# Attending both batches of a head pair in one run, ahead of the third step's transposes

## The diff under test

In the third step of a pair both batches of the pair before are attended, one behind the other, and the transposes of that step come behind them; the first step has no attention any more. Each batch has its own half of the context bank, so that one ScalarE copy and one VectorE subtraction of 512 columns, in the fourth step, take the place of two of 256. The last pair keeps its two attentions, copies and splits.

```diff
+            def copy_both_ctx(t):
+                act.wait_ge(s["attended"], t * B + B)
+                nc.scalar.activation(ctxT_hi[:, t, :], bank[CTX_BANK][:, :], ACT.Copy).then_inc(s["ctx_hi"], B)
...
                 if u == 1 and t:
-                    copy_ctx(t - 1, 0)
                     if t < HP - 1:
                         copy_B(t - 1)
...
                 if u == 3 and t:
-                    copy_ctx(t - 1, 1)
+                    copy_both_ctx(t - 1)
                 if u and k >= 3:
                     copy_probT(k - 2)
                 exponentials(k)
...
+            def both_ctx_split_lo(t):
+                hold("ctx_hi", t * B + B)
+                v.tensor_tensor(ctxT_lo[:, t, :], bank[CTX_BANK][:, :], ctxT_hi[:, t, :].bitcast(F32),
+                                ALU.subtract).then_inc(s["ctx_lo"], B)
...
                 if u == 1 and t:
-                    ctx_split_lo(t - 1, 0)
...
                 if u == 3 and t:
-                    ctx_split_lo(t - 1, 1)
+                    both_ctx_split_lo(t - 1)
                 row_max(k)
...
             def attend(t, b):
 
                 hold("probT_copied", t * UNITS + 2 * (b + 1))
-                if t + b:
-                    hold("ctx_lo", t * B + b)
+                if t:
+                    hold("ctx_lo", t * B + (b if t == HP - 1 else 0))
                 else:
                     hold("A_lo_made", EARLY)
                 for c in range(NL):
                     for h in range(2):
-                        last = mm(bank[CTX_BANK][DC * h:DC * h + DC, 0:S], kv[:, b * NL + c, 0, :],
+                        last = mm(bank[CTX_BANK][DC * h:DC * h + DC, b * S:(b + 1) * S], kv[:, b * NL + c, 0, :],
                                   probT[b][h][:, c, :], start=(c == 0), stop=(c == NL - 1))
...
+                if u == 2 and t:
+                    attend(t - 1, 0)
+                    attend(t - 1, 1)
+                if u == 2 and EARLY <= t + 2 < HP:
+                    fold_r(t + 2)
                 if k >= 2:
                     transposes(k - 2)
                 if u == 0 and t:
-                    attend(t - 1, 0)
                     if t < HP - 1:
                         fold_b(t - 1)
...
-                if u == 2 and t:
-                    attend(t - 1, 1)
-                if u == 2 and EARLY <= t + 2 < HP:
-                    fold_r(t + 2)
```

More of the change, by code:

```diff
@@ L411, in copy_ctx @@
                 act.wait_ge(s["attended"], t * B + b + 1)
-                copy(ctxT_hi[:, t, b * S:(b + 1) * S], bank[CTX_BANK][:, 0:S], "ctx_hi")
+                copy(ctxT_hi[:, t, b * S:(b + 1) * S], bank[CTX_BANK][:, b * S:(b + 1) * S], "ctx_hi")
+            def copy_both_ctx(t):
+                act.wait_ge(s["attended"], t * B + B)
+                nc.scalar.activation(ctxT_hi[:, t, :], bank[CTX_BANK][:, :], ACT.Copy).then_inc(s["ctx_hi"], B)
             def first_weights_hi(q):
@@ L576, in ctx_split_lo @@
                 hold("ctx_hi", t * B + b + 1)
-                v.tensor_tensor(ctxT_lo[:, t, b * S:(b + 1) * S], bank[CTX_BANK][:, 0:S],
+                v.tensor_tensor(ctxT_lo[:, t, b * S:(b + 1) * S], bank[CTX_BANK][:, b * S:(b + 1) * S],
                                 ctxT_hi[:, t, b * S:(b + 1) * S].bitcast(F32),
                                 ALU.subtract).then_inc(s["ctx_lo"], 1)
+            def both_ctx_split_lo(t):
+                hold("ctx_hi", t * B + B)
+                v.tensor_tensor(ctxT_lo[:, t, :], bank[CTX_BANK][:, :], ctxT_hi[:, t, :].bitcast(F32),
+                                ALU.subtract).then_inc(s["ctx_lo"], B)
             def fold_lo(f):
```

## The computation

```python
# B=2 batches, S=256 queries, l=512 keys, H=16 heads, width 64
q_hk = (hidden_q @ Wq.T).reshape(b, s, H, K)
q_big = jnp.einsum('bshk,hkq->bshq', q_hk, w_kc_q)
kv_rope = kv_c * cos[None] + _rotate_half(kv_c) * sin[None]
q_r = jnp.einsum('bshq,hqr->bhsr', q_big, W_qr)
k_r = jnp.einsum('bld,hdr->bhlr', kv_rope, W_kr)
scores = jnp.einsum('bhsr,bhlr->bhsl', q_r, k_r)
attn = jax.nn.softmax(scores, axis=-1)
ctx_c = jnp.einsum('bhsl,bld->bhsd', attn, kv_rope)
ctx_lat = jnp.einsum('bhsd,hkd->bshk', ctx_c, w_kc_kv)
out = ctx_lat.reshape(b, s, H * K) @ Wo.T
...
x = x + jnp.tanh(g_xattn[0]) * _L0_xattn_ref(_layernorm(x, axis=-1), ctx_512, ...)
x = x + jnp.tanh(g_ffn[0]) * _L0_ffn_ref(_layernorm(x, axis=-1), ...)
```

## The kernel as it stood

| what | before |
|---|---|
| time, median of 3 runs (lowest to highest) | 298.11 us (297.62 to 298.12) |
| profiled execution, its own time | 297.77 us |
| span of that execution | 296.0 us |
| TensorE (PE) busy | 286.4 us, 97% |
| VectorE (DVE) busy | 228.1 us, 77% |
| ScalarE (ACT) busy | 153.3 us, 52% |
| granted TensorE clock, mean | 0.999 |
| context matmuls (L965) busy | 31.2 us |
| ScalarE copy, 128 x 512 from a bank (L516), mean | 598 ns |
| VectorE subtract-like operation, 128 x 512 with a bank as input (L769), mean | 687 ns |

### One profiled run, no edit

One profiled execution on the slowest core, in us unless ns is written; L12 is line 12 of the kernel. 1 busy time (PEld: TensorE's weight loads), 2 busy tenths in 40 slices (PEclk: granted clock), 3 DMA queues, 4 the chain that ended last, 5 costly groups with the idle time before them and its releaser, 6 DMA issues.

```text
span 296.0 us, 5346 instructions
## 1 busy us (share of the span) xinstructions
PE 286.4 (97%) x1882; PEld 236.0 (80%) x1882; DVE 228.1 (77%) x413; ACT 153.3 (52%) x310; POOL 67.3 (23%) x48
## 2 busy tenths in 40 slices
PE   8998999999999999999999899999999999999995
PEld 3876777777777776788888788888888888888895
DVE  4797696969696969653788978877787878877886
ACT  3586877777777778883555233223322333233310
POOL 1600000000000000240100443454344434443320
PEclk9999999999999999999999999999999999999999
DMA  7940404040301320121010644554455555544102
GB/s 225 308 104 1 128 3 128 2 128 2 128 0 47 128 89 0 28 81 55 0 55 18 189 141 143 170 175 136 150 159 170 138 156 156 177 154 143 43 0 71
DMA packets 14722, 30.56 MB, mean 103 GB/s; under 512 B 2352, under 2 KB 3504, under 8 KB 14704
## 3 DMA queue, kind: packets, MB, share of 16 engines
q1 hardware_dynamic: 14704, 30.32, 33.4%
HBM read 29.66 MB, written 0.66 MB: 102 GB/s over the span
## 4 chain that ended last, share of the span: by engine, by line
PE 86%; DVE 6%; ACT 5%; issue 2%; DVEq 0%
PE twin L1080 30%; PE twin L1131 15%; PE twin L965 9%; PE twin L952 8%; PE twin L937 5%; PE twin L984 4%; PE twin L938 4%; PE twin L905 3%; PE twin L994 2%; ACT prob L402 2%; PE twin L869 2%; PE twin L852 2%; PE twin L885 1%; DVE nmax L645 1%; DVE Q L788 1%
## 5 line engine op out<-in xcount | busy, mean ns | idle before, releaser
L315 POOL TENSOR_TENSOR ffn_lo<-ffn_raw,ffn_hi 128x768 fp32r<-128x768 f32 x33 | 60.9, 1846 | 181.9 <-ACT ffn_hi L351 181.9
L516 ACT ACTIVATE probT<-twin 128x512 f32<-128x512 f32 x32 | 19.1, 598 | 80.5 <-PE twin L1080 80.5
L1080 PE MATMUL twin<-nT_hi,ffn_hi 128*128 128x512 f32 (+1 forms) x144 | 54.5, 378 | 0.0
L1080 PE MATMUL twin<-nT_lo,ffn_hi 128*128 128x512 f32 (+1 forms) x144 | 54.2, 377 | 0.0
L1080 PE MATMUL twin<-nT_hi,ffn_lo 128*128 128x512 f32 (+1 forms) x144 | 54.2, 376 | 0.0
L1131 PE MATMUL twin<-ffn_hi,Q 128*128 128x256 f32 x264 | 51.7, 280 | 0.8 <-DVE Q L790 0.8
L783 DVE TENSOR_TENSOR prob<-probT 128x512 f32<-128x512 f32 x29 | 45.6, 1572 | 2.2
L351 ACT ACTIVATE probT<-twin 128x1024 f32<-128x1024 f32 x32 | 33.0, 1030 | 25.6 <-PE twin L952 25.4
L645 DVE TENSOR_REDUCE nmax<-twin 128x2 f32<-128x1024 f32 x32 | 39.1, 1221 | 8.7 <-PE twin L938 8.0
L402 ACT ACTIVATE prob<-twin,nmax 128x512 f32<-128x512 f32 x64 | 43.4, 689 | 3.3 <-DVE nmax L645 3.3
L1131 PEld LDWEIGHTS twin<-ffn_hi,Q 128*128 128x128 f32 x264 | 42.5, 188 | 2.7 <-DVE Q L790 1.0
(11 more groups left out here) (119 smaller groups left out, 388.9 us busy)
## 6 DMA issues: line engine op xcount, KB each, us to landing
ffn_raw<-in_w_experts SPq DMA_DIRECT2D x33, 384.0 KB, 3.4
probT<-routed SPq DMA_DIRECT2D x60, 128.0 KB, 2.9
raw_a<-in_w_fold_a SPq DMA_DIRECT2D x8, 320.0 KB, 4.5
raw_b<-in_w_fold_b SPq DMA_DIRECT2D x8, 320.0 KB, 3.3
ffn_raw<-in_w_fold_r SPq DMA_DIRECT2D x8, 288.0 KB, 3.9
x_sb<-in_x SPq DMA_DIRECT2D x2, 256.0 KB, 4.1
result<-normed SPq DMA_DIRECT2D x4, 128.0 KB, 1.8
ctx_sb<-in_ctx SPq DMA_DIRECT2D x2, 128.0 KB, 4.6
```

The lines of the kernel that those rows point to most:

```text
L315: nc.gpsimd.tensor_tensor(ffn_lo[slot][:, :], ffn_raw[slot][:, :], ffn_hi[slot][:, :].bitcast(F32), ALU.subtract).then_inc(s["w_lo"], 1)
L1080: last = mm(dst[:, cols], w, y[:, c, cols], start=(n == 0), stop=(n == 3 * NC - 1))
```

## Expected

TensorE was taken to bound the attention stage, nearly without idle time, with no matmul removed. Losses of 13 us at pair borders, 6 us in first steps and 1 us at the end summed to 20 us: 317 us, range 308 to 322.

## On the chip

The edit cost 8.8% of the run time.

| what | before | after |
|---|---|---|
| time, median of 4 runs (lowest to highest) | 297.87 us (297.61 to 298.12) | 323.80 us (323.24 to 325.47) |
| ratio after to before, 95% interval | | 1.0878 (1.0858 to 1.0899) |
| profiled execution, its own time | 297.77 us | 324.04 us |
| span of that execution | 296.0 us | 322.2 us |
| TensorE busy | 286.4 us | 295.3 us |

What follows compares the result with a forecast made beforehand.

Steps and rivals of the forecast that it cites:

- The main cause: Third step: transposes move from 81.04 to about 83.8, so ScalarE's and VectorE's in-order work delays the next pair's fold.
- The border term: Next pair's fold can start at about 89.9, not 87.68: 2.2 us TensorE idle at each of six borders, 13 us.
- The term of the first step: Second step's transposes wait for the copy of the first step's, without the attention between: 0.8 to 1.1 us, seven times, 6 us.
- The end term: At the kernel's end about 1 us more shows, as the projections fill most of the rest.
- saved instructions: On ScalarE and VectorE, about 0.2 and 0.1 us a pair, said to lie inside the waits.

## Afterwards

### Why the prediction was right in direction and too low

The forecast was 317 us in a range of 308 to 322, as 13 us at the pair borders, 6 us in the first and second steps and 1 us at the end. It was slower, as forecast, but 323.8 us, 25.9 us more than before in place of about 19. (The three terms make 20 us, which on 298.1 is 318 and not 317.)

**The main cause holds.** Putting both attentions ahead of the third step's transposes makes these 2.8 us later against the fourth step's scores. ScalarE takes its work in order: their copy, the exponentials, the context copy. VectorE has the split of that copy ahead of the row maximum and the fold copy for which TensorE waits. With TensorE's new order kept and ScalarE's context copy alone moved one step earlier, into its idle time, the kernel took 307.3 us in place of 323.8: nearly two thirds of the loss is this queue, on ScalarE and then on VectorE, with the slow clock that goes with its waits. With the copy and split of both batches merged and both attentions left in their places, the kernel took 298.2 us against 298.1, so the order of the matmuls is the cause. The Trainium skill, page "TensorE: Matmul & The Clock Gate", section "Architectural detail: the array is 16× 32×32, not 1× 128×128", says that ScalarE and VectorE are strictly first in, first out; the trace agrees, as ScalarE idled 3.93 us at the transposes' copy, while the attention that the context copy behind it needed had been done for the last 1.5 us of them (111.84 + 3.67 = 115.51, against 117.01).

**The border term, 2.2 us, was right.** The chain from the transposes to the next pair's fold was put at 6.1 us and took 6.15, against 3.9 of TensorE's own work: 2.3 us.

**The term of the first step, 0.8 to 1.1 us a pair, was right in size but not in its cause.** It was put down to the second step's transposes, which wait for the copy of the first step's. In the trace 0.56 us of it came earlier, ahead of the second step's scores, where the fold into the output weights waits for the low part on VectorE, and only 0.20 us at the transposes. That the size fits is thus in part luck. Moving the first attention alone cost 10 us, a pair growing from 14.98 to 15.95 us. A pair at full clock took 18.11 us after the change, 3.13 more than before; the two terms gave 3.0 to 3.3. Nor do they stand apart as the sum has them: with the first attention put back into the first step and the second left ahead of the transposes, the kernel took 324.0 us, as the fold behind the second attention then waited 0.97 us a pair for the low part of the queries.

**What failed is the step from waits to time: the sum took TensorE's clock as granted in full.** It has no term for a slower clock behind the new waits. The fourth step's scores stand behind all that was moved, in both kernels. Here are the transposes in the fourth step of the first pair (pair 0), ahead of which nothing was moved, and these scores in pairs 1 and 6, before:

```profile
24.73 1.04 PE L952 MATMUL twin<-con,prob 128*128 128x128 f32 x8
...
39.69 0.50 PE L937 MATMUL twin<-K_hi,Q 128*128 128x512 f32 x1
...
113.83 0.50 PE L937 MATMUL twin<-K_hi,Q 128*128 128x512 f32 x1
```

and after:

```profile
25.21 1.04 PE L959 MATMUL twin<-con,prob 128*128 128x128 f32 x8
...
41.25 0.48 PE L944 MATMUL twin<-K_hi,Q 128*128 128x512 f32 x1
...
134.43 0.48 PE L944 MATMUL twin<-K_hi,Q 128*128 128x512 f32 x1
```

Between the scores of pair 1 and those of pair 6 the kernel lost 19.0 us (93.18 against 74.14), where five times 2.2 + 0.86 is 15.3. Of the 3.7 us that the sum lacks, 2.7 are clock: two of the five pairs had stretches at half clock, and with filler matmuls in the wait for the fold no pair had one, and the five pairs took 2.7 us less (90.50 in place of 93.18). The last 1.0 us lies mostly in the first of these pairs, which waited 1.71 us for its fold and not 1.42, and in the last, which lost 3.5 us and not 3.1. The whole kernel gained only 1.2 us by the filler (322.6 in place of 323.8; 2.3 by the ratios to before), as waits left bare then had slow stretches of their own. The Trainium skill, page "TensorE: Matmul & The Clock Gate", section "Part 1: The HAM clock gate", says that a monitor of how busy TensorE has been halves its clock; this trace agrees, with a granted clock of 0.50 behind a wait of 1.42 us, and full clock back once the engine had been busy again.

**The end term, 1 us, was mis-sized, and the start a little.** From the fourth step's scores of pair 6 to the end the loss was 5.6 us (187.8 us against 182.2), where a last border of 2.2, 0.9 for its first step and the 1 us gave 4.1. The longer waits of after from 133 to 170 us on TensorE:

```profile
140.23 1.06 PE L959 MATMUL twin<-con,prob 128*128 128x128 f32 x8 [1.91 <-DVE prob L662]
144.06 1.09 PE L959 MATMUL twin<-con,prob 128*128 128x128 f32 x8 [0.63 <-ACT probT L351]
146.22 0.36 PE L991 MATMUL twin<-Bout_hi,ctxT_hi 128*128 128x256 f32 x1 [1.07 <-DVE Bout_lo L575]
...
158.90 0.36 PE L991 MATMUL twin<-Bout_hi,ctxT_hi 128*128 128x256 f32 x1 [0.45 <-DVE ctxT_lo L586]
160.63 1.06 PE L959 MATMUL twin<-con,prob 128*128 128x128 f32 x8 [0.78 <-DVE prob L662]
```

At the last border no fold stands, and TensorE lost the time at the first step's transposes, which waited 1.91 us for VectorE's division (0.49 before). The projections did not fill what they were taken to fill: they wait themselves, for the split of the output weights (1.07 us, 0.47 before) and for the context's low part (0.45). Up to the fourth step's scores of pair 1 the kernel lost 1.6 us (41.25 against 39.69) where 0.9 was counted; 0.5 of that stood there ahead of anything that was moved (25.21 against 24.73), and the rest is the second step's transposes of pair 1, which waited 2.06 us. So 3.7 in the five pairs, 1.5 at the end and 0.7 at the start, about 6 us, is what the sum of 20 us lacks, and the clock is the largest part of it.

**What did not matter.** With the merged copy and split alone the kernel took 298.2 us against 298.1, as the forecast had it: saved instructions on engines that wait are worth nothing.

### What to carry to other kernels

Moving matmuls ahead of others on a full TensorE is free for TensorE and not for what hangs on the ones moved back: follow the result of the delayed group through each in-order engine, and past it to the next instruction in each queue that TensorE needs. When an operation whose input is long there stands behind one whose input now comes late, move it ahead: here one ScalarE copy, one step earlier, was worth over 16 us. Matmuls between a result and its reader cover latency, so price their removal as well, and where waits like these 1.42 us come back in every pair, look in the granted clock for slow stretches on top of them (2.7 us in five pairs here).

### What the runs showed of the hardware beyond that

- The granted clock fell to 0.50 though no wait of TensorE near it was longer than 1.42 us. Of four waits of the same 1.42 us (ending at 64.98, 85.36, 103.47 and 122.04 us), the first and the third were followed by a slow stretch, the second and the fourth were not.
- The slow stretch behind the first lasted about 6.8 us, and that pair took 20.37 us in place of 18.11; in the other one, about 3.4 us long, it took 18.58. Part of the slow work thus went into waits that were there anyway.
- With ten matmuls of 256 columns on zeros (1.26 us in all) in the same wait, no slow stretch followed it at any of five borders, where without them two of five had one.
